# Causal masks of two score passes: identity blocks of 32x32 on TensorE in place of a wide mask product and GpSimd's zeroing

### What is the reference?

```python
# layer 1 (grouped-query attention, 128 queries x 128 keys, 4 key heads shared by 16 query heads)
attn = jnp.einsum('bqhd,bkhd->bhqk', q, k) * scale
attn = jnp.where(jnp.tril(ones((S, S))), attn, -inf)
out  = jnp.einsum('bhqk,bkhd->bqhd', softmax(attn, -1), v)
# layer 3 (cross-attention, 128 queries x 77 keys)
scores = jnp.einsum('bhqd,bhkd->bhqk', q, k) / sqrt(HEAD_DIM)
scores = jnp.where(jnp.triu(ones((Tq, Tk)), k=1), -inf, scores)
out    = jnp.einsum('bhqk,bhkd->bhqd', softmax(scores, -1), v)
```

### Which lines change?

Both passes of both layers get their mask on TensorE, after the scores, as products of 32x32 blocks of the identity (row tile r, column block c) with a 32-row strip of a mask; only the columns that a block of 32 needs are touched. GpSimd's zeroing and its places in the order are left out; the value products wait for ScalarE's exponentials directly. Two wider mask tiles are made once at the start. The orders of the other engines and the filling matmuls (`FILL`) stay.

```diff
-NCONST, NLATER = 11, 20
+NCONST, NLATER = 11, 26
-POOL_MASK = ("f1", "x3")
+POOL_MASK = ()
...
+            def by_slot(bank, i, rows, n):
+                return bank[rows, 512 * i:512 * i + 4 * n].rearrange("p (j n) -> p j n", j=SUBS)
+
+            def mask_blocks(o, pairs_of, blocks):
+                for rows, k0, n, mask in blocks:
+                    for p in pairs_of:
+                        for i in range(2):
+                            r = 2 * p + i
+                            width = mask.shape[1]
+                            ins = mm(by_slot(o[p].bank, i, rows, n)[:, :, k0:k0 + width], identb[quad(r), 32 * r:32 * r + rows.stop - rows.start],
+                                     mask[quad(r)].unsqueeze(1).broadcast_to([32, SUBS, width]), start=False, stop=True)
+                        if mask is blocks[-1][3]:
+                            ins.then_inc(o[p].full, 1)
+
+            def keys_after(keys):
+                return [(quad(c), min(32 * c, keys - 1), keys, after[:, 0:max(keys - 32 * c, 1)]) for c in reversed(range(QUADS))]
+
+            def queries_before(keys):
+                return [(slice(32 * c, min(32 * c + 32, keys)), 0, TOK, before[:, 96 - 32 * c:128 if 32 * c + 32 <= keys else 96 + keys - 32 * c])
+                        for c in range((keys + 31) // 32)]
...
 # f1s (x3s alike, with 4 * CTX columns and keys_after(CTX))
-                        for p in pairs_of:
-                            for i in range(2):
-                                mm(o[p].bank[:, 512 * i:512 * i + 512], identb[:], over_heads(causal[:]), start=True, stop=False)
                         for v in range(2):
...
-                                             ..., start=False, stop=(v == 1))
-                                if v == 1:
-                                    ins.then_inc(o[p].full, 1)
+                                       ..., start=(v == 0), stop=False)
+                        mask_blocks(o, pairs_of, keys_after(TOK))
...
 # f1t (x3t alike, with queries_before(CTX))
-                                             qmG[rows, b % 2, j // 2, :], start=masked, stop=(masked or j == SUBS - 1))
-                                if j == SUBS - 1:
-                                    ins.then_inc(o[p].full, 1)
+                                       qmG[rows, b % 2, j // 2, :], start=(j == 0), stop=False)
+                        mask_blocks(o, pairs_of, queries_before(TOK))
...
 # GpSimd's constants
-                then(pool.memset(causal[:], 0.0))
-                then(pool.affine_select(out=causal[:], ...))
-                then(pool.memset(causalT[:], 0.0))
-                then(pool.affine_select(out=causalT[:], ...))
+                then(pool.memset(blockrow[:], 0.0))
+                for q in range(1, QUADS):
+                    then(pool.affine_select(out=blockrow[:], in_=blockrow[:], compare_op=ALU.is_ge, fill=32.0 * q, base=32 * q - 1,
+                                            pattern=[[0, 1]], channel_multiplier=-1))
+                ahead = aTg[:, 0:TOK]
+                then(pool.iota(ahead, pattern=[[-1, TOK]], ...))
+                then(pool.tensor_scalar(ahead, ahead, blockrow[:], 0.0, ALU.subtract, ALU.is_ge))
+                then(pool.tensor_scalar(after[:], ahead, 1.0, BIG, ALU.subtract, ALU.mult))
+                then(pool.iota(ahead, pattern=[[1, TOK]], base=-96, ...))
+                then(pool.tensor_scalar(ahead, ahead, blockrow[:], 0.0, ALU.add, ALU.is_ge))
+                then(pool.tensor_scalar(before[:], ahead, 1.0, BIG, ALU.subtract, ALU.mult))
```

More of the change, by code:

```diff
@@ L82 @@
     ("A", "gpsimd"):
[L83 to L86, removed]
+        "wwwwwaaaadagggagggghhggggggghhdgaggghghghhgggggwighhggigggggghhgggjadhhggghhiaagggggghhiggggngjgdhgg"
+        "hgggghhgnghhniingggggghgghggggjgggghhgagnghhanghdhaiaigngggjggghghggggghhggggggghnhhnhdiianjgggagggg"
+        "ghhgggngggghhngggdgghhhhigggggggghhgggigjhhdgggngggghghhghnggggngnhhgiigggggghhgggjghnhgggnhhiinjnnn"
+        "nn",
     ("B", "gpsimd"):
@@ L89 @@
     ("C", "gpsimd"):
-        "aaaabaaaabaaddaaaddaaadadabddaddafdfdaddabddddfdfdddddbddfdddfdddbddfddddbfddddffddddbddddffdddddddd"
-        "fddddfddff",
+        "aaaabaaaabaaaaaaaaaabaaffaabffbffbfbfffbffffff",
 }
@@ L218, in four_layers @@
         identb = sb("identb", [128, 128], BF16)
-        causal = sb("causal", [128, 128], BF16)
-        causalT = sb("causalT", [128, 128], BF16)
+        after = sb("after", [128, TOK], BF16)
+        before = sb("before", [128, TOK], BF16)
+        blockrow = sb("blockrow", [128, 1])
         diag = sb("diag", [128, SUBS, QUADS])
@@ L482, in _ @@
             mm = pe.matmul
-            def over_heads(mask):
-                return mask.unsqueeze(1).broadcast_to([mask.shape[0], 4, mask.shape[1]])
+            def by_slot(bank, i, rows, n):
[15 more added lines that the diff above has]
+                        for c in range((keys + 31) // 32)]
             def units(layer):
@@ L806, in f1s @@
                                     rows = quad(2 * p + i)
-                                    ins = mm(o[p].bank[:, 512 * i + 256 * v:512 * i + 256 * v + 256], qg[rows, v, tokens(b)],
-                                             subg[rows, b, 2 * v:2 * v + 2].rearrange("p j k -> p (j k)"), start=False, stop=(v == 1))
-                                if v == 1:
-                                    ins.then_inc(o[p].full, 1)
+                                    mm(o[p].bank[:, 512 * i + 256 * v:512 * i + 256 * v + 256], qg[rows, v, tokens(b)],
+                                       subg[rows, b, 2 * v:2 * v + 2].rearrange("p j k -> p (j k)"), start=(v == 0), stop=False)
+                        mask_blocks(o, pairs_of, keys_after(TOK))
             def f1t(g):
@@ L830, in f1t @@
                             pe.wait_ge(m.drained, m.n + 1)
[L831 to L835, removed]
                         for j in range(SUBS):
@@ L839, in f1t @@
                                     rows = quad(2 * p + i)
-                                    ins = mm(o[p].bank[:, 512 * i + 128 * j:512 * i + 128 * j + 128], subg[rows, b, j, :],
-                                             qmG[rows, b % 2, j // 2, :], start=masked, stop=(masked or j == SUBS - 1))
-                                if j == SUBS - 1:
-                                    ins.then_inc(o[p].full, 1)
+                                    mm(o[p].bank[:, 512 * i + 128 * j:512 * i + 128 * j + 128], subg[rows, b, j, :],
+                                       qmG[rows, b % 2, j // 2, :], start=(j == 0), stop=False)
+                        mask_blocks(o, pairs_of, queries_before(TOK))
             def f1v(g):
@@ L1093, in x3s @@
                             pe.wait_ge(c.drained, c.n + 1)
-                        for p in pairs_of:
-                            for i in range(2):
-                                mm(o[p].bank[:, 512 * i:512 * i + 4 * CTX], identb[:], over_heads(causal[:, 0:CTX]), start=True, stop=False)
                         for v in range(2):
@@ L1101, in x3s @@
                                     c0 = 512 * i + 2 * CTX * v
[L1102 to L1105, removed]
+                                    mm(o[p].bank[:, c0:c0 + 2 * CTX], q3[rows, g % 2, v, tokens(b)],
+                                       sub3[g % 2][rows, b, 2 * v:2 * v + 2].rearrange("p j k -> p (j k)"), start=(v == 0), stop=False)
+                        mask_blocks(o, pairs_of, keys_after(CTX))
             def x3t(g):
@@ L1125, in x3t @@
                             pe.wait_ge(m.drained, m.n + 1)
[L1126 to L1131, removed]
                         for j in range(SUBS):
@@ L1135, in x3t @@
                                     rows = quad(2 * p + i)
[L1136 to L1139, removed]
+                                    mm(o[p].bank[0:CTX, 512 * i + 128 * j:512 * i + 128 * j + 128], sub3[g % 2][rows, b, j, :],
+                                       qm3[rows, b % 2, j // 2, :], start=(j == 0), stop=False)
+                        mask_blocks(o, pairs_of, queries_before(CTX))
             def x3v(g):
@@ L2219, in constants @@
                 then(pool.tensor_copy(identb[:], ident[:]))
-                then(pool.memset(causal[:], 0.0))
-                then(pool.affine_select(out=causal[:], in_=causal[:], compare_op=ALU.is_ge, fill=-BIG, base=0,
-                                        pattern=[[-1, 128]], channel_multiplier=1))
+                then(pool.memset(blockrow[:], 0.0))
+                for q in range(1, QUADS):
+                    then(pool.affine_select(out=blockrow[:], in_=blockrow[:], compare_op=ALU.is_ge, fill=32.0 * q, base=32 * q - 1,
+                                            pattern=[[0, 1]], channel_multiplier=-1))
                 yield
-                then(pool.memset(causalT[:], 0.0))
-                then(pool.affine_select(out=causalT[:], in_=causalT[:], compare_op=ALU.is_ge, fill=-BIG, base=0,
```

(8 more changed lines are left out.)

### What did one profiled run look like?

How to read it: one execution, slowest core, us unless ns; L and a number is a source line. 1 busy time by engine, 2 the same in 40 slices (tenths; PEclk the granted TensorE clock), 3 DMA queues, 4 the chain that set the end, 5 groups by cost and what they waited for, 6 DMA issues and landing times. The chain is left out here.

```text
span 1512.0 us, 37205 instructions
## 1 busy us (share of the span) xinstructions
PE 1257.8 (83%) x14516; PEld 971.5 (64%) x14517; DVE 1039.6 (69%) x2439; ACT 838.2 (55%) x2675; POOL 843.0 (56%) x851
## 2 busy tenths in 40 slices
PE   5788889878888888888888778778887578998997
PEld 4666677665767666666666756666665156776776
DVE  4457786886876786777679689887654856555562
ACT  3697665546458548646947645563534454434431
POOL 3048496596476437841773783884230767434342
PEclk8588877998968989898899899999998788999999
DMA  6000000000000000000000000001000000000000
GB/s 162 5 2 2 1 1 1 2 1 1 21 1 2 21 2 1 2 21 2 1 21 2 1 2 2 17 10 46 1 24 35 18 2 2 10 10 9 16 9 15
DMA packets 26693, 19.04 MB, mean 13 GB/s; under 512 B 6520, under 2 KB 24216, under 8 KB 26392
## 3 DMA queue, kind: packets, MB, share of 16 engines
q1 hardware_dynamic: 24936, 15.78, 3.6%
q10 hardware_dynamic: 1584, 0.89, 0.2%
HBM read 12.73 MB, written 3.93 MB: 11 GB/s over the span
## 5 line engine op out<-in xcount | busy, mean ns | idle before, releaser
L1217 ACT ACTIVATE arena<-bank 128x512 f32<-128x512 f32 (+5 forms) x363 | 186.8, 545 | 276.1 <-PE bank L508 86.9
L1629 DVE TENSOR_REDUCE arena<-pair 128x8 f32<-128x1024 f32 (+2 forms) x224 | 240.5, 1096 | 116.9 <-PE pair L558 46.7
L2252 POOL TENSOR_SCALAR_AFFINE_SELECT arena<-arena 128x1024 f32<-128x1024 f32 (+1 forms) x128 | 141.7, 1118 | 253.6 <-ACT arena L1434 137.4
L2307 POOL TENSOR_TENSOR arena<-arena 128x512 f32<-128x512 f32 x160 | 187.8, 1174 | 50.8 <-DVE arena L1746 44.3
L1264 ACT ACTIVATE arena<-pair,arena 77x128 f32<-77x128 f32 x512 | 178.2, 371 | 30.6 <-DVE arena L1629 24.4
L2312 POOL TENSOR_TENSOR arena<-arena 128x512 f32<-128x512 f32 x128 | 179.0, 1398 | 10.0
L503 PE MATMUL bank<-ident 128*128 128x128 f32 x780 | 126.3, 303 | 10.6 <-POOL subscale L2203 4.3
L2328 POOL TENSOR_TENSOR arena<-arena 128x512 f32<-128x512 f32 x64 | 67.6, 1070 | 120.4 <-ACT arena L1217 80.4
L503 PEld LDWEIGHTS bank<-ident 128*128 128x128 f32 x780 | 110.2, 211 | 29.1 <-issue 12.6
L1601 ACT ACTIVATE arena<-pair 77x1024 f32<-77x1024 f32 x64 | 63.1, 1016 | 109.5 <-PE pair L1136 101.8
L1264 ACT ACTIVATION_READ_ACCUMULATOR arena<-pair,arena 77x1 f32 x512 | 108.9, 213 | 0.0
(11 more groups left out here) (300 smaller groups left out, 3032.0 us busy)
## 6 DMA issues: line engine op xcount, KB each, us to landing
arena<-in_ctx_turned SPq DMA_DIRECT2D x16, 154.0 KB, 3.1
arena<-in_x SPq DMA_DIRECT2D x8, 256.0 KB, 4.2
out<-arena SPq DMA_DIRECT2D x8, 256.0 KB, 2.3
spill<-arena SPq DMA_DIRECT2D x7, 256.0 KB, 2.0
arena<-spill SPq DMA_DIRECT2D x7, 256.0 KB, 4.7
arena<-in_ctx SPq DMA_DIRECT2D x8, 154.0 KB
arena<-in_ctx_turned SPq DMA_DIRECT2D x1, 1232.0 KB, 5.9
wexp<-in_L_ffn_expert_w SPq DMA_DIRECT2D x1, 512.0 KB, 4.4
```

Source lines behind the costliest of these rows:

```text
L1217: return act.activation(dst, src, func, bias=bias, scale=scale)
L1629: return dve.tensor_reduce(dst, src, X, op, **kw)
L2252: return pool.affine_select(out=e, in_=e, compare_op=ALU.is_ge, fill=0.0, base=0, pattern=[[0, 8], [1, 128]], channel_multiplier=-1)
L2307: pool.tensor_tensor(into, xvs[:, b, ex * SHD:(ex + 1) * SHD].unsqueeze(1).broadcast_to([128, SH, SHD]), gates[g % 2][:, b, 0:SH, ex].unsq ...
```

### How long did it take before?

| | |
|---|---|
| median of three runs | 1510.29 us |
| profiled execution, span | 1512.0 us |
| TensorE busy | 1257.8 us (83%) |
| VectorE busy | 1039.6 us (69%) |
| ScalarE busy | 838.2 us (55%) |
| GpSimd busy | 843.0 us (56%) |
| GpSimd's zeroing (L2252), part of it | 128 instructions, 141.7 us |
| wide mask products of TensorE (L802, L1096) | 128 + 128 instructions |

### Did it help?

The kernel now needs 0.77% less time.

| | before | after |
|---|---|---|
| median, timed together (20 runs each) | 1514.69 us | 1502.58 us |
| ratio after / before | | 0.9923, 95% interval 0.9899 to 0.9947 |
| profiled execution, span | 1512.0 us | 1499.5 us |
| part A, to the maximum over all sequences | 1170.4 us | 1155.6 us |
| part B, to the first product with the down weights | 44.2 us | 44.9 us |

The kernel became 0.77% faster, about 12 us, where 1515 us and a slight loss were forecast. In the two profiles all of it lies in part A, which is 14.8 us shorter; part C is 1.5 us longer. Every ratio here leaves out executions in which the clock was disturbed, and it can differ from the ratio of the two medians by some tenths of a per cent.

A forecast was written before the change was run, and what follows sets the result against it. TensorE was taken to bound the last layers, with layer 1 shared among engines. 1510.3 us plus 8 for layer 3's added mask products less 3 for layer 1's shorter way gave about 1515 us, range 1496 to 1532.

The forecast's parts named there:

- TensorE sets the pace in layer 3, layer 1 is shared among the engines: Last layers: TensorE busy 93.2 of 100 us, other engines at 57 and below; layer 1: TensorE at 83%, nobody saturated.
- GpSimd's release is worth the 5.5 us that TensorE waited for it, and some 3 us of shorter way: Nearly all in layer 1: 5.5 us of TensorE's waits saved, some 3 us more between exponentials and value products.
- In layer 3 GpSimd was never late, so nothing is gained there: Layer 3: GpSimd itself idled 115.5 us for ScalarE, so taking its maskings away releases TensorE no sooner.
- A record costs at least 28 ns and four tiles run side by side, so the blocks take 0.55, 0.55, 0.45 and 0.34 us: TensorE's query-major and key-major masks, layers 1 and 3: 0.2 and 0.3 us more per sequence, about 6 and 9 us.
- Of those 15 us, 8 of layer 3's 9 and all 6 of layer 1's reach the end: TensorE's added mask time: 8 us count in layer 3, where it is the chain; layer 1's 6 stand against 5.5 of waits.
- The strongest way to the other side: Layers 0 and 1: GpSimd's freed queue releases TensorE and ScalarE sooner, blocks fill idle TensorE time; 20 us back, about 1493.

### Why the prediction missed

The forecast was 1515 us, a loss of 5; measured were 1502.58 us against 1514.69, a gain of 12 (ratio 0.9923). The time lay inside the stated range, the direction did not.

**The main cause of the gain is that GpSimd no longer zeroes the exponentials.** With the zeroing left out of the kernel before, and its places in GpSimd's order with it, the time fell by 0.95% (interval 0.65 to 1.25%), 14 us, at the same mean granted clock (0.903 against 0.902). With the zeroing put back beside the blocks into the kernel after, the ratio to the kernel before rose from 0.9923 to 1.0086, 25 us (18 to 31 by the two intervals).

What TensorE's exchange of masks is worth depends on the order in which the steps are told. Beginning with the zeroing left out (14 us less), the blocks in the second pass cost 17 us (0.9905 to 1.0019) and the blocks in place of the wide first mask give back 14.5 (to 0.9923): 3 us net, less than the noise of the two ratios. Beginning with the first mask (2.4 us less), the blocks in the second pass cost 15 us with the zeroing kept (0.9984 to 1.0086), and the zeroing left out gives back 25. Both ways end at the measured -12, because they are differences of the same ratios. In both the gain comes with the zeroing, and the exchange of masks with the zeroing kept is a loss, 13 us (ratio 1.0086).

Step by step:

- *TensorE sets the pace in layer 3, layer 1 is shared among the engines.* This held: the second mask as blocks, with the wide first mask kept, made part C 9 us longer, for 8.3 us of new products there, and part A 10 us shorter in its profile.
- *GpSimd's release is worth the 5.5 us that TensorE waited for it, and some 3 us of shorter way.* This is the step that failed. It was worth 14 us, and 25 with TensorE's new work. A power over 128x4 elements put in place of each zeroing, of about the same length (1.04 us against 1.12), with the same waits for ScalarE and the same places in the order, made the kernel as fast as leaving the zeroing out (ratio 0.9902), although TensorE's wait for it was 7.2 us. The wait that I had priced was thus not what made up the cost. The cost went with the data that the zeroing moved. One way that it takes is seen: a VectorE addition of 1.49 us took 2.12 beside a zeroing and 1.49 beside the power, and VectorE, with the same instructions, was busy 1039.6 us with the zeroing and 1028.6 with the power. A wait table names who came last at a semaphore; an instruction that was only made longer by another engine appears in it as VectorE's.
- *In layer 3 GpSimd was never late, so nothing is gained there.* Nothing speaks against it. Without any second mask part C, which holds layer 3, was 5.2 us shorter in its profile, but TensorE's same 4,474 records were busy 5.9 us less there, at a granted clock of 0.98 against 0.96. With the zeroing cut to an eighth part C was as long as before (297.3 us against 297.5), with the power 1 us shorter (296.5).
- *A record costs at least 28 ns and four tiles run side by side, so the blocks take 0.55, 0.55, 0.45 and 0.34 us.* The mechanism was right, the sizes were too large: 0.36, 0.37, 0.29 and 0.26 us. The 28 ns came from FP32 products on four tiles of 128x32; bf16 blocks on sixteen tiles follow each other after about 23 ns in layer 1 (0.36 us for 16) and 18 in layer 3 (0.29 us for 16). The four wide products took 0.96 and 0.62 us from start to start, not 0.9 and 0.5. I forecast 15 us more for TensorE; by its starts it had 9.6 us less.
- *Of those 15 us, 8 of layer 3's 9 and all 6 of layer 1's reach the end.* The sizes were wrong, so the sum can't be checked as it stands. By the times, the second mask counted nearly in full (20 us of starts, 17 of time), and what was spared in the first pass only by half (30 us of starts, 14.5 of time), or by 2.4 us with the zeroing still there. In both steps of the first pass the mean granted clock fell as well, from 0.906 to 0.900 and from 0.902 to 0.888.
- *The strongest way to the other side*, GpSimd's queue released from its stops for ScalarE, gave 1493 us, a gain of 17, nearer to the measured 12 than the forecast, but for a reason that the power in place of the zeroing refutes: that kernel kept its stops for ScalarE (236 us against 253) and by its time lost none of the gain.

What stays open is the whole path from the traffic to the time. VectorE's longer instructions are not all of it: in the kernel after with the zeroing put back, VectorE was busy only 4 us more (1033.8 against 1029.6) and the time was 25 us longer. And zeroing an eighth of the data, at 0.35 us, took the same 11 us off VectorE as the power did but gained only 6 us (interval 1 to 11).

TensorE's granted clock goes with the rest. A straight line through the executions of one and the same kernel falls by 7 to 10 us for each 0.01 of it, in every kernel timed eight times or more. By 8 us for each 0.01, an estimate, the power's clock (0.909 against 0.900) stands for 7 of its 15 us, that of the zeroing put back (0.887 against 0.900) for 10 of its 25, and that of the first mask alone in blocks (0.888 against 0.902) for 11 us, against which it came out 2.4 us faster. Without a second mask (0.903 against 0.902) and with the zeroing cut to an eighth (0.901 against 0.900) it stands for 1 us at most. At equal clocks the power would thus gain about 8 us, near the 6 of the short zeroing and 6 less than with no zeroing at all. So up to 6 us may still be GpSimd's time in the way; the intervals of 5 us to either side don't tell. These kernels also leave other values for TensorE to multiply than the kernel before, which the one with the zeroing put back doesn't. Whether the traffic lowers the clock, by way of TensorE's waits for VectorE or otherwise, no run shows, as no experiment held it fixed.

### What carries over to other kernels?

Price an operation moved off an engine not by the waits that name it alone, but also by the other engines' instructions that run beside it. Find those that overlap it in the timeline and compare each with the same instruction alone (2.12 us against 1.49 here). Don't take the median less the minimum of a line as the price: 1376 less 808 ns over 32 additions would be 18 us, and the removal gave back 2.5. To tell time in the way from traffic, put an operation of the same length that moves next to no data in its place; here it settled what the wait table had told wrongly. Put the mean granted clock beside every time: executions of one kernel at 0.91 and at 0.90 differed by some 8 us here. And size small products by products of the same kind: the same tiles and the same type.

### What did the runs show of the hardware?

- Sixteen bf16 products on 32x32 tiles, 5,120 columns in all, took 0.36 us from the first start to the next operation's, at a granted clock of 2.4 GHz (0.58 us at 1.2 GHz). Going from row tiles of 32x128 to the 32x32 blocks cost no more than going to the value products' tiles of 128x32: the sixteen FP32 records before it took 1.08 us to the next start with the blocks behind them (after) and 1.07 us with the value products behind them (before).
- Executions of one and the same kernel differed by their mean granted clock: the kernel after took 1486.69 us at 0.914 and 1508.93 us at 0.886, some 8 us for each 0.01. Sparing TensorE work may lower it: with the blocks in the first pass alone the mean clock was 0.888 against 0.902, and the 30 us that TensorE was spared came to 2.4 us. Whether the one caused the other wasn't tried.
- A VectorE addition of two SBUF tiles (128x1280, 1.49 us) took 2.12 us beside GpSimd's selects over 128x1024, of which the one begun meanwhile took 2.34 us instead of 1.09; beside GpSimd's power over 128x4 the addition stayed at 1.49 us.
- GpSimd's power over 128x4 elements took 1.04 us, nearly as long as its select over 128x1024 (1.12 us on the mean), and cost the kernel nothing that could be measured, where the select cost 14 us.
